# Attention pairs: probabilities turned by VectorE and a bounce through DRAM instead of by TensorE, with written-out groups

## The edit

Of the 128 pairs, 118 get their probabilities turned without TensorE: pairs 0 and 6 to 15 of the first group, all 16 of the six middle groups and pairs 0 to 10 of the last. Step Z is one VectorE transpose of 32x32 blocks into `probT`, after which the sync engine writes `probT` to a DRAM tensor, waits for that, and reads it back with four transfers so that the blocks change places; step H then splits what has landed. The other 10 pairs keep T, now with step U for the copies. `prob`, `pT_hi` and `pT_lo` have one buffer where they had two. All groups are written out in the program, with new lists of steps. The steps D and K put the sync engine's weight loads at places in that list.

```diff
-        with eng.Fori(1, NG - 1) as g:
+        for g in range(1, NG - 1):
             body(g, MIDDLE)
...
+MIDDLE = listed("""
+    S0 L0.5 H-2 X0 D0 D1 P0.3 P1.1 R0 Z0
+    S1 W0.0 O-2 K2 H-1 W0.1 X1 R1 L0.3 P1.6 P1.2 Z1 W0.2 O-1 E-1 L1.2
+    S2 P1.7 H0 X2 R2 W0.3 W0.4 Z2 P1.4
+    S3 L1.4 O0 H1 W0.5 X3 R3 P1.5 Z3 L1.5 O1 W0.6 D2 K3 W0.7 H2
+    S4 E1 X4 P1.3 R4 Z4
+    S5 L1.3 D3 Q0.1 O2 X5 R5 Q0.6 H3 Q0.2 P2.1 Z5 D4 M0.2 Q0.7 O3
+    S6 E3 H4 X6 R6 Q0.4 D5 Z6 P2.6 M0.4 K4 O4 P2.2
+    S7 H5 X7 L2.2 P2.7 R7 P2.4 L2.4 O5 E5 H6 P2.5 Z7
...
+    S14 E11 P4.6 X14 R14 P4.2 Z14
+    S15 L4.2 O12 H13 P4.7 X15 R15 P4.4 L4.4 O13 P4.5 Z15 E13
+""")
...
+        def bounce_pair(g, steps, n):
+            turn = bounces(g, n)
+            sp.wait_ge(block_turned, turn + 1)
+            if landings(g, n) > 64:
+                sp.wait_ge(bounce_in[n % 2], landings(g, n) - 64)
+            sp.dma_start(bounce[n % 2], probT[:, :]).then_inc(bounce_out, 16)
+            sp.wait_ge(bounce_out, 16 * (turn + 1))
+            if g * PAIRS + n >= 2:
+                sp.wait_ge(o_done, g * PAIRS + n - 1)
+            side = P // BLOCKS
+            for c in range(BLOCKS):
+                sp.dma_start(
+                    pT[c * side:(c + 1) * side, n % 2].rearrange("j (a n) -> j a n", a=BLOCKS),
+                    bounce[n % 2][:, c * 3 * side:(c + 1) * 3 * side].rearrange("(a j) n -> j a n", a=BLOCKS),
+                ).then_inc(bounce_in[n % 2], 16)
...
+            for step in steps:
+                kind, n = step[0], step[1]
+                if kind == "D":
+                    load_vo(g, n, source(g, n if steps is not LAST else 0, order[n]))
+                elif kind == "K":
+                    load_qk(g, n)
+                elif kind == "Z":
+                    bounce_pair(g, steps, n)
...
+                elif kind == "H":
+                    act.wait_ge(bounce_in[n % 2], landings(g, n))
+                    if g * PAIRS + n:
+                        act.wait_ge(o_done, g * PAIRS + n)
+                    nc.scalar.activation(by_block(pT_hi[:, :]), landed(n)[:, 0:2], ACT.Copy).then_inc(pT_hi_done, 1)
...
                     dve.wait_ge(s_done, g * PAIRS + n + 1)
+                    if is_turned(g, n - 1):
+                        dve.wait_ge(t_done, turned(g, n - 1))
+                    elif n or steps is not FIRST:
+                        dve.wait_ge(block_turned, bounces(g, n - 1) + 1)
...
+                elif kind == "Z":
+                    dve.wait_ge(norm_done, g * PAIRS + n + 1)
+                    if bounces(g, n):
+                        dve.wait_ge(bounce_out, 16 * bounces(g, n))
+                    nc.vector.transpose(probT[:, :], prob[:, :].rearrange("p (b c n) -> p c b n", b=3,
+                                                                          c=BLOCKS)).then_inc(block_turned, 1)
...
+                elif kind == "H":
                     dve.wait_ge(pT_hi_done, g * PAIRS + n + 1)
+                    nc.vector.tensor_tensor(by_block(pT_lo[:, :]), landed(n)[:, 0:2], by_block(as_f32(pT_hi[:, :])),
+                                            ALU.subtract).then_inc(pT_ready, 1)
```

More of the change, by code:

```diff
@@ L64 @@
 LAST_MIXES = {U2: 1, C11: 2, C11_LO: 3, C12: 4, C12_LO: 5}
[L67 to L76, removed]
 AHEAD_V = range(BATCH)
@@ L80 @@
 HALF_D = DM // 2
[L81 to L122, removed]
+BY_DIGIT = {"1": P1, "2": P2, "3": P3, "4": P4, "5": P5, "6": P6, "7": P7}
+def listed(text):
+    steps = []
+    for word in text.split():
+        kind, rest = word[0], word[1:].split(".")
+        if kind in "PLQM":
+            steps.append((kind, int(rest[0]), BY_DIGIT[rest[1]]))
+        else:
+            steps.append((kind, *(int(n) for n in rest)))
+    return steps
@@ new lines @@
+FIRST = listed("""
+    D0
+    S0 X0 D1 R0 L0.5 P0.3 Z0
+    S1 P1.1 X1 L0.3 P1.6 R1
+    S2 P1.2 T1 L1.2 H0 X2 Q0.1 P1.7 O0 K2 U1 R2 P1.4 O1
+    S3 T2 E1 U2 X3 L1.4 D2 R3 D3 P1.5 Q0.6 Q0.2 O2
+    S4 T3 U3 L1.5 X4 K3 R4 M0.2 Q0.7 P1.3
+    S5 O3 L1.3 E3 T4 U4 X5 R5 P2.1 P2.6
+    S6 O4 T5 U5 X6 R6 Q0.4 D4 P2.2 Z6
+    S7 K4 M0.4 L2.2 O5 P2.7 E5 X7 R7 P2.4 D5 Z7 L2.4 P2.5 W1.0
+    S8 H6 W1.1 L2.5 X8 R8 P2.3 O6 Z8
+    S9 L2.3 X9 Q0.5 R9 H7 Z9 P3.1 W1.2 M0.5 Q0.3 Q1.1
+    S10 O7 H8 E7 X10 R10 M0.3 Q1.6 Q1.2 M1.2 K5 Q1.7 Z10
+    S11 P3.6 O8 H9 X11 R11 P3.2 L3.2 Q1.4 P3.7 M1.4 P3.4 W1.3 Z11 L3.4 W1.4 O9 H10 E9
+    S12 X12 Q1.5 R12 P3.5 M1.5 Z12 W1.5 O10
+    S13 L3.5 X13 Q1.3 M1.3 H11 R13 P3.3 D6 D7 W1.6 L3.3 Z13 O11 W1.7
+    S14 E11 H12 X14 R14 P4.1 Z14
+    S15 P4.6 P4.2 L4.2 O12 P4.7 H13 X15 R15 P4.4 L4.4 P4.5 O13 Z15 E13
@@ new lines @@
+""")
[8 more added lines that the diff above has]
+    S7 H5 X7 L2.2 P2.7 R7 P2.4 L2.4 O5 E5 H6 P2.5 Z7
+    S8 L2.5 X8 P2.3 W1.0 O6 R8 W1.1 Z8 L2.3 Q0.5 M0.5 W1.2 H7
+    S9 Q0.3 Q1.1 X9 P3.1 R9 O7 Z9 H8 E7 M0.3 Q1.6 Q1.2
+    S10 X10 R10 P3.6 O8 M1.2 Z10
+    S11 H9 K5 Q1.7 X11 R11 Q1.4 P3.2 M1.4 W1.3 L3.2 P3.7 P3.4 O9 Z11 L3.4 H10 W1.4 E9
+    S12 X12 Q1.5 R12 P3.5 M1.5 O10 Z12 L3.5
+    S13 W1.5 D6 Q1.3 H11 M1.3 X13 R13 P3.3 Z13 L3.3 W1.6 P4.1 W1.7 D7 O11 H12
+    S14 E11 P4.6 X14 R14 P4.2 Z14
+    S15 L4.2 O12 H13 P4.7 X15 R15 P4.4 L4.4 O13 P4.5 Z15 E13
@@ new lines @@
+""")
+LAST = listed("""
+    H-2
+    S0 X0 L0.5 D0 K2 P0.3 P1.1 W0.0 O-2 R0 D1 H-1 Z0
+    S1 X1 W0.1 L0.3 R1 P1.6 P1.2 W0.2 Z1 O-1 E-1 W0.3
+    S2 H0 X2 L1.2 P1.7 R2 P1.4 Z2 W0.4 O0
+    S3 H1 L1.4 X3 R3 W0.5 P1.5 Z3 W0.6 O1 L1.5 W0.7 D2 K3
+    S4 E1 H2 X4 P1.3 R4 Z4 L1.3 D3 Q0.1 O2 H3
+    S5 X5 Q0.6 Q0.2 R5 M0.2 Z5 P2.1 Q0.3
+    S6 O3 H4 E3 X6 D4 R6 P2.6 P2.2 Z6 O4 M0.3 L2.2 P2.7 H5 P2.4
+    S7 L2.4 X7 D5 R7 Z7 O5 Q1.1 Q1.6
+    S8 E5 H6 X8 R8 Q1.2 P2.5 M1.2 Q1.3 Z8 L2.5
+    S9 M1.3 O6 H7 X9 R9 P2.3 L2.3 P3.1 Z9 O7 P3.6
+    S10 E7 H8 X10 R10 P3.2 Z10 L3.2 P3.7 O8 P3.4
+    S11 L3.4 H9 X11 P3.5 W1.0 W1.1 O9 H10 E9 O10 R11
+    S12 T11 U11 X12 R12 L3.5 P3.3 W1.2
+    S13 O11 E11 T12 U12 X13 R13 L3.3 W1.3 W1.4
+    S14 O12 T13 U13 X14 R14 W1.5 W1.6 O13 E13
+    S15 T14 U14 X15 W1.7 R15 W2.0 W2.1 O14 T15 U15 W2.2 O15 E15 W2.3 W2.4 W2.5 W2.6
@@ L123 @@
+""")
+LAST = LAST + [
     ("W", 2, NT - 1, slice(0, HALF_D)), ("W", 2, NT - 1, slice(HALF_D, DM))]
 def adds(steps):
-    return ([] if steps is FIRST else [("W", 0, 0), ("W", 0, 1)]) + [s for s in steps if s[0] == "W"]
+    return [s for s in steps if s[0] == "W"]
 def is_long(step):
@@ L143, in turns @@
     else:
-        before = [("P", 0, P7), ("W", 0, 0), ("W", 0, 1)]
+        before = [("P", 0, i) for i in (P1, P6, P7)]
     return len(before), before + [s for s in steps if s[0] in "PQW" and is_long(s) == long]
@@ L167 @@
     + value_forms(0, "V24", "VS1", "VS3", "VS2") + forms(4, *HEAD_BEGIN) + value_forms(0, "V67")
-    + forms(4, P2, "S4", P7, P4) + value_forms(0, "VS4", "V35") + forms(4, P5, P3) + WO[2:4]
-    + forms(5, *HEAD_BEGIN) + forms(5, P2, "S4", P7))
+    + forms(4, P2, "S4", P7, P4) + value_forms(0, "VS4", "V35") + forms(4, P5, P3)
+    + forms(5, *HEAD_BEGIN[:-1]) + WO[2:4] + forms(5, P6, P2, "S4", P7))
 LAST_SPLITS = [task for task in SPLITS if task[0] == "form" and task[1] < GH or task[0] == "wv" and task[1] == 1
@@ L177 @@
 AHEAD_PIECES = 4
-QK_LOADS = {1: (2, 3), 5: (4, 5)}
 RING = 2
@@ L181 @@
 TOEP_AFTER = 6
+BLOCKS = 4
 def matmul3(nc, out, w_hi, w_lo, x_hi, x_lo, first, last):
@@ L1404, in attention @@
     acc, xT_hi, xT_lo, ident, _, banks, y_done = shared
-    w_qk, w_v, w_o, mask_dram, out = ins
+    w_qk, w_v, w_o, mask_dram, bounce, out = ins
     v_hi, v_lo, v_full, oT_hi, oT_lo, wo_hi, wo_lo, v_rest = late_sb
@@ L1408, in attention @@
      wvo_stage, mask) = lasting_sb
-    prob, p_full, pT_hi, pT_lo, top, total, inv, u3v = pair_sb
+    prob, probT, pT, pT_hi, pT_lo, top, total, inv, u3v = pair_sb
     HALF_G = GH * DH // 2
@@ L1412, in attention @@
     LONG, SHORT, S, O = (0, 1), (3, 6, 2), 4, 7
+    SHORT_FROM = 1
     mask_loaded = sem("mask_loaded")
@@ L1446, in attention @@
     t_done = sem("t_done")
+    block_turned = sem("block_turned")
+    bounce_out = sem("bounce_out")
+    bounce_in = [sem(f"bounce_in{i}") for i in range(2)]
     pT_hi_done = sem("pT_hi_done")
@@ L1534, in turn_bank @@
         ring = LONG if long else SHORT
-        return banks[:, ring[(taken.index(step) - (len(taken) if steps is FIRST else own)) % len(ring)]]
+        at = taken.index(step) - (len(taken) if steps is FIRST else own) + (0 if long else SHORT_FROM)
+        return banks[:, ring[at % len(ring)]]
     def o_part(steps, n):
@@ L1556, in row_tiles, with bounces, same_side, landings @@
     def row_tiles(p):
-        yield 0, prob[:, p % 2, 0:P], banks[:, S + p % 2, 0:P], mask[:, P:2 * P]
-        yield 1, prob[:, p % 2, P:3 * P], banks[:, S + p % 2, 2 * P:4 * P], mask[:, :]
+        yield 0, prob[:, 0:P], banks[:, S + p % 2, 0:P], mask[:, P:2 * P]
+        yield 1, prob[:, P:3 * P], banks[:, S + p % 2, 2 * P:4 * P], mask[:, :]
+    by_vector, by_tensor = [], []
+    for g in range(NG):
```

(70 more changed lines are left out.)

## What the kernel has to compute

```python
scores = jnp.einsum('bqhd,bkhd->bhqk', q[..., :DN], k) * scale
scores = jnp.where(causal[None, None], scores, NEG_INF)
probs = jax.nn.softmax(scores, axis=-1)
attn = jnp.einsum('bhqk,bkhd->bqhd', probs, v).reshape(B, S, H * DV)
return jnp.einsum('bse,ed->bsd', attn, wo)
```

## Where the time went without the edit

| what | value |
|---|---|
| median of 3 runs (1087.8 to 1088.04) | 1088.01 us |
| span of the profiled execution | 1086.1 us |
| TensorE (PE) busy, share of the span | 1081.5 us, 100% |
| VectorE (DVE) busy | 746.5 us, 69% |
| ScalarE (ACT) busy | 561.8 us, 52% |
| GpSimd (POOL) busy | 741.4 us, 68% |
| PE's share of the chain that ended last | 96% |
| of it PE's turning, line 2074 | 4% (384 instructions, 62.7 us busy) |
| of it the first O and S matmuls of full precision, lines 2093 and 2065 | 3% each |
| ACT's copy of the turned second keys, line 1967 (goes away with T) | 36.4 us busy |
| large DMA queue, share of 16 engines | 15.2% |

### Its profile

One profiled execution on the slowest core, in us unless ns is written; L12 is line 12 of the kernel. 1 busy time (PEld: TensorE's weight loads), 2 busy tenths in 40 slices (PEclk: granted clock), 3 DMA queues, 4 the chain that ended last, 5 costly groups with the idle time before them and its releaser, 6 DMA issues.

```text
span 1086.1 us, 21396 instructions
## 1 busy us (share of the span) xinstructions
PE 1081.5 (100%) x6376; PEld 957.6 (88%) x6376; DVE 746.5 (69%) x1842; ACT 561.8 (52%) x1690; POOL 741.4 (68%) x1030
## 2 busy tenths in 40 slices
PE   9999999999999999999999999999999999999999
PEld 8888878998998898889888988898899889988987
DVE  7598965567767666776667666666667666676675
ACT  4445221134745555556556646654665466555663
POOL 4777567997938972977487648864795579379911
PEclk9999999999999999999999999999999999999999
DMA  5111342111200210111011101110111022001102
GB/s 174 40 59 41 105 137 68 57 37 40 79 20 20 79 40 21 40 60 39 20 59 40 39 19 59 40 39 19 60 48 49 0 60 73 25 16 57 45 1 78
DMA packets 23875, 54.39 MB, mean 50 GB/s; under 512 B 3424, under 2 KB 4000, under 8 KB 23648
## 3 DMA queue, kind: packets, MB, share of 16 engines
q1 hardware_dynamic: 23488, 52.84, 15.2%
q10 hardware_dynamic: 288, 0.52, 0.1%
HBM read 51.26 MB, written 2.10 MB: 49 GB/s over the span
## 4 chain that ended last, share of the span: by engine, by line
PE 96%; POOL 3%; DVE 1%; issue 0%; ACT 0%; POOLq 0%; DVEq 0%
PE banks L186 28%; PE banks L187 28%; PE banks L188 28%; PE banks L2074 4%; PE banks L2093 3%; PE banks L2065 3%; POOL acc L534 1%; PE banks L1315 1%; POOL form_lo L1639 0%; PE banks L1177 0%; DVE mixed L883 0%; PE banks L1365 0%; POOL form_hi L1637 0%; POOL tT_lo L540 0%; POOL wc_lo L488 0%
## 5 line engine op out<-in xcount | busy, mean ns | idle before, releaser
L1639 POOL TENSOR_TENSOR form_lo<-wqk_stage,form_hi 128x256 fp32r<-128x256 f32 x192 | 141.7, 738 | 16.0
L1693 POOL TENSOR_SCALAR vf_hi<-wvo_stage 128x512 fp32r<-128x512 f32 (+1 forms) x48 | 26.3, 547 | 168.3 <-PE banks L188 155.0
L1973 ACT ACTIVATE prob<-prob,top 128x128 f32<-128x128 f32 (+1 forms) x256 | 115.7, 460 | 15.9 <-DVE top L2002 15.7
L1979 ACT ACTIVATE prob<-prob,inv 128x128 f32<-128x128 f32 (+1 forms) x256 | 102.7, 451 | 38.5 <-DVE inv L2008 38.5
L2002 DVE CUSTOM_DVE_ANT_0 prob<-banks,mask 128x128 f32<-128x128 f32 (+1 forms) x256 | 81.3, 355 | 59.4 <-PE banks L188 46.4
L2020 DVE TENSOR_TENSOR acc<-acc,banks 128x512 f32<-128x512 f32 x129 | 86.8, 677 | 35.9 <-PE banks L188 35.7
L186 PE MATMUL banks<-tT_hi,form_hi 128*128 128x512 f32 x256 | 105.6, 412 | 0.0
L187 PE MATMUL banks<-tT_lo,form_hi 128*128 128x512 f32 x256 | 100.2, 391 | 0.0
L188 PE MATMUL banks<-tT_hi,form_lo 128*128 128x512 f32 x256 | 100.1, 391 | 0.0
L186 PE MATMUL banks<-wo_hi,oT_hi 128*128 128x512 f32 x240 | 95.9, 400 | 0.0
L188 PE MATMUL banks<-wo_hi,oT_lo 128*128 128x512 f32 x240 | 93.6, 390 | 0.0
(11 more groups left out here) (351 smaller groups left out, 3730.1 us busy)
## 6 DMA issues: line engine op xcount, KB each, us to landing
wqk_stage<-in_w_qk SPq DMA_DIRECT2D x32, 512.0 KB, 3.2
wvo_stage<-in_w_v SPq DMA_DIRECT2D x34, 256.0 KB, 2.7
wvo_stage<-in_w_o SPq DMA_DIRECT2D x32, 256.0 KB, 2.7
wd_stage<-in_w_down SPq DMA_DIRECT2D x22, 256.0 KB, 2.6
gu_stage<-in_w_gu SPq DMA_DIRECT2D x10, 512.0 KB, 3.3
out<-acc SPq DMA_DIRECT2D x7, 256.0 KB, 2.0
acc<-in_x SPq DMA_DIRECT2D x6, 256.0 KB, 6.5
tab<-in_w_comb SPq DMA_DIRECT2D x1, 1300.0 KB, 6.0
```

What stands on the lines that cost most here:

```text
L1639: nc.gpsimd.tensor_tensor(form_lo[:, part], src[:, :], as_f32(form_hi[:, part]), ALU.subtract).then_inc(form_ready, 1)
L1973: ins = nc.scalar.activation(pr, pr, ACT.Exp, bias=top[:, n % 2, r:r + 1], scale=-1.0, accum_out=total[:, n % 2, r:r + 1])
L1979: ins = nc.scalar.activation(pr, pr, ACT.Copy, scale=inv[:, n % 2, r:r + 1])
```

## On the chip

Change in run time: -1.6%.

The changed kernel takes 1071.37 us (median of 3 runs, 1070.56 to 1071.37) against 1088.01: a ratio of 0.9844, with a 95% interval of 0.9828 to 0.9859. That is 16.6 us less. The profiled execution spans 1068.7 us, 17.4 less than before.

A forecast was written before the change was run, and what follows sets the result against it. TensorE was taken to bound the kernel, busy 1081.5 of 1086.1 us. 38 us saved less 5 to 9 given back left about 30, a floor near 1057; about 9 us of waits gave 1066 us, range 1050 to 1096.

The forecast's parts named there:

- TensorE sets the end, and turning a pair held it 0.32 us, 38 us for 118 pairs: On TensorE: each pair's turning takes 0.24 us, 0.32 with the slower matmul behind; 118 pairs bring 38 us off the end.
- 5 to 9 us given back because the full-precision matmuls of O (probabilities times values) and S (scores) stand apart: On TensorE in the new lists: each further change of precision costs about 0.08 us, some 5 to 9 us over the kernel.
- About 9 us of waits from the serial softmax and the landings: TensorE waits about 9 us, expected because one probability buffer stops a pair's softmax, nearly 4 us with hand-overs, overlapping the next.
- a slot of about 5.5 us: Time per pair into which the serial softmax, transpose and hand-overs of nearly 4 us must fit, beside VectorE's other work.
- The way through DRAM fits into the distance from Z to H: Between transpose and split: a trip estimated at 6 us, while the lists leave 7 to 10 us of TensorE's work.
- VectorE has room for a transpose a pair: On VectorE: one transpose a pair of half a microsecond, about 55 us, less than its 340 us idle.

## Review

### Why the prediction was right in direction and high in its gain

**TensorE sets the end, and turning a pair held it 0.32 us, 38 us for 118 pairs: right.** In a middle group the 48 turning matmuls covered 3.9 us from start to start, and the 16 matmuls behind them kept 0.08 us more than the pace, 5.2 us in all. With the order of before kept, and all 128 pairs turned by VectorE without the way through DRAM, the kernel took 1057.96 us, 30.3 less than before, while losing 8.4 to a new wait of the output projection, which together makes 38.7 of the 41 that this price says for 128 pairs.

**5 to 9 us given back because the full-precision matmuls of O (probabilities times values) and S (scores) stand apart: wrong, it was about nothing.** The two of an O take 0.14 us in front of a rounded one (604.06 to 604.20), whose successor then comes 0.08 us late, 0.22 us together. Next to an S, as before, they took 0.22 us too (615.43 to 615.65). The 0.08 us was counted as added, though the neighbouring S had cost as much. Three lines of the changed kernel, then two of the kernel before:

```profile
604.06 0.39 PE L2199 MATMUL banks<-pT,v_full 128*128 128x128 f32 x2
604.20 0.48 PE L204 MATMUL banks<-tT_hi,form_hi 128*128 128x512 f32 x1
604.51 0.39 PE L205 MATMUL banks<-tT_lo,form_hi 128*128 128x512 f32 x1
```

```profile
615.43 0.39 PE L2093 MATMUL banks<-p_full,v_full 128*128 128x128 f32 x2
615.65 0.39 PE L2065 MATMUL banks<-k_full,q_full 128*128 128x128 f32 x2
```

**About 9 us of waits from the serial softmax and the landings: this is the step that failed, in its size and in its source.** The 38 us came to 17 in the end, so 21 were lost, and no wait of TensorE's matmuls for the softmax or a landing is recorded. The main cause of the missing gain is that the new lists put only 1.97 us of TensorE's work between a head's product P4, from which its keys are made, and the scores that need these keys, where the chain VectorE, ScalarE twice, VectorE takes 2.42 us. At three places in every middle group TensorE waits 0.45 us for that (0.61 from start to start), and with two places in the first group that makes 13.3 us of the 21. It was shown from several sides. With 0.28 us taken out of that chain, on ScalarE, which is half idle, the kernel took 1066.05 us (about 4 us less than the changed kernel at an equal mean clock) and the waits fell from 9.4 to 5.0 us. With the old lists, VectorE's turning and nothing through DRAM, 1057.96 us, the waits in front of the scores were gone at the same load of VectorE. With the new lists and TensorE's turning, 1156.07 us, they were there, 8.9 us, though the turning itself waited 31.9 us at the place it was given. The prediction compared the distance from VectorE's transpose (Z) to the step that uses it (H) with the way through DRAM, but did not go through the other distances that the new lists changed. It also set the softmax against a slot of about 5.5 us, which is that of the shorter pairs: a middle group of 104.55 us has 16 slots, 6.5 us each on average.

**That the forecast came within 5.4 us of the measured 1071.37 is in part luck.** The 5 to 9 us for the order of O and S were not lost, and the waits with what followed them took about 20 us where 9 were forecast; the two errors pull against each other.

**The way through DRAM fits into the distance from Z to H: right, nearly.** Without it the kernel took 1067.3 us, so it cost about 4 us, or 2.5 us between two executions with an equal clock. In the 30 of 118 pairs in which ScalarE's step H waited for the landing, it started 5.2 to 8.5 us after the end of the transpose, so the estimate of 6 us a trip was short for some, namely where weight loads stand ahead: the sync engine's timeline has one write behind two of them, and the reads only 3.4 us after it, while VectorE's transpose had been done at 599.30.

```profile
600.02 0.90 SPq L1632 DMA_DIRECT2D wvo_stage<-in_w_v  x2
601.03 0.39 SPq L1644 DMA_DIRECT2D bounce<-probT  x1
604.45 1.75 SPq L1650 DMA_DIRECT2D pT<-bounce  x4
```

**VectorE has room for a transpose a pair: right.** The estimate was half a microsecond, 55 us in all (118 times half a microsecond is 59); it took 574 ns, 67.7 us. With three quarters of it taken away from nearly all pairs, VectorE had 35 us less to do and the kernel took 1068.77 us, only 2.6 less.

The rest of the 21 us lies in the last group, where two products with the values (O9 and O10) have only the copies on ScalarE and VectorE between them that the second needs (2.1 us), and where there is one other wait (1.1 us), in matmuls at a lower clock behind the first of these, and in small gaps. Moving one step of the output projection in front of the thirteenth pair's scores (S12) in the middle groups removed the six waits there and made six for a value product instead (1072.5 us). So it is shown that the lists hold TensorE; whether some order of the new kind is free of such holes is open.

### What to carry to other kernels

When a change comes with a new order of work, count for each chain that leaves the bottleneck engine and returns to it how much work of that engine stands in between, in the old order and in the new, not only for the chain that the change is about. A wait of the bottleneck on an engine that is half idle is a matter of length and place, and taking load off that engine need not do anything for it: here 35 us less work on VectorE left the waits at 9.5 us, and 0.28 us less in the chain cut them from 9.4 to 5.0. Moving a step to fill such a hole takes it from another place, so look at where the step stood.

### What the runs showed of the hardware

VectorE's remainder of the turned probabilities took 419 ns with one input in PSUM, and with both in SBUF 550 ns on average. Of 82 of them between 440 and 960 us, worked out from the timelines, the 31 that ran beside no two-input operation of GpSimd, or for at most 0.1 us, took 0.38 to 0.43 us, and the 51 that did took 0.62 us on average and up to 0.94. In the kernel before, with one input in PSUM, none of the 128 took more than 0.43 us, though 90 ran beside such an operation. The Trainium skill, SBUF — State Buffer, section "SBUF: two separate sides", says that a VectorE operation with two SBUF inputs and a GpSimd operation that reads SBUF exclude each other. The lengths here go that way, though 16 of the 31 ran beside one-input operations of GpSimd, which read SBUF too, and these left no mark.

Behind the 1.87 us wait in the last group, the granted clock of the changed kernel stood at 0.72 on average for 5 us, and TensorE did 22 matmuls. After the same wait of the run without ScalarE's copy of the keys it stayed at 1.00, with 31. Columns: stretch, length, busy time (instructions) of PE, PEld, DVE, ACT, POOL, then clock, DMA share, GB/s; first the changed kernel, then that run.

```profile
1037.00:1042.00 5.00, 5.00 (x22) 4.33 (x22) 2.47 (x9) 2.71 (x10) 1.26 (x2) 0.72 0.01 2
```

```profile
1034.00:1039.00 5.00, 5.00 (x31) 4.41 (x30) 3.22 (x12) 3.76 (x13) 2.96 (x4) 1.00 0.00 0
```

The clock has two levels, 1.2 and 2.4 GHz, so 0.72 is a mixture of both. Before it fell TensorE had been idle for that wait. The matmuls from 1035.76 to 1040.30 took 4.54 us, and the same ones took 2.94 in the other run, so the lower level cost 1.6 us. Behind the same wait the clock also fell without the way through DRAM, and stayed at 1.00 with a quarter of the transpose and with one step moved in front of S12; in the last of these it fell to the lower level behind a wait of 1.54 us at the start of the first middle group instead. What decides was not tested.
